# Expert masks tile by tile, and products of zeros in TensorE's waits from the attention's tail to the end

## The chip, the core and the metric

One Trainium2 chip, one core. The metric is the time of one execution in microseconds on the device; the values shown are single executions and their median. Before the change: 786.32, 784.47 and 784.85 us, median 784.85.

## What is computed

A block over 4 sequences of 256 tokens with 256 features, all in f32 at its borders (`x` is 4 x 256 x 256, so 1024 tokens):

```python
x = x + attn(gru(cond, x))          # a GRU over time, then causal attention with rotary positions,
                                    # 16 differential heads, RMS norm, output projection
h = cond2(x)                        # per sequence: 8 block sums, keys, softmax over blocks, projection,
                                    # added to x, layer norm with gamma and beta
idx = argmax(h @ router_w.T)        # one of 8 experts for each token
y = 0
for e in range(8):                  # weights ternary, activations rounded to 8 bits per token
    g, u = bitlinear(h, wg[e]), bitlinear(h, wu[e])
    d = bitlinear(relu(g) ** 2 * u, wd[e])
    y = y + where(idx == e, d, 0)
x = x + y
```

## The kernel before

The kernel is written engine by engine: one block of code for each of SyncE, GpSimd, ScalarE, VectorE and TensorE, each with its own order, joined by counting semaphores (`wait_ge` before, `then_inc` after). Nothing is scheduled by a tool: an engine runs its rows in the order of the text, and a wait stops everything behind it on that engine. Some 657 us are a loop over 32 blocks of 8 time steps, in which the recurrence and the attention of earlier blocks run side by side. Nothing of the change lies there.

What follows is the tail, in which all 1024 tokens are handled as 8 tiles of 128 (`NT = 8`, `half = 4`). PSUM has 8 banks of 128 x 512 f32: `bR bZ bN bS bA bO bP bM`. In order:

- **Normalisation** (L747 to L798, L1107 to L1109): squares on ScalarE, a product with a block matrix on TensorE (`variance`, L1478), root on ScalarE, reciprocal and multiplication on VectorE, four quarters. The last two quarters' variances stand behind the loop.
- **Output projection** (L1577) into `x1_banks`, the residual on VectorE (L1113), and sums over blocks of tokens (L1584). Tiles 0 to 3 need the first half of the normalised values (`an_rdy` 2), tiles 4 to 7 the second.
- **Block scores** (L1588), the softmax over blocks by one row (L1592, L1594 on TensorE, L1119 to L1140 on VectorE), and the second projection (L1597).
- **Layer norm** on VectorE, ScalarE and GpSimd (L1145 to L1163, L808, L640); TensorE has nothing to do until tile 0 is normalised (`y_rdy`).
- **Router** (L1607, L1613): for each tile two f32 transposes into `bR` or `bZ`, a copy by ScalarE (L813), and products with 8 columns into `bM`. VectorE (L1171 to L1178) makes the one-hot choice `ohb` from the logits, then quantises `y` to `nq` in three passes (L1181, L1185, L1189) and forms the scale factors (L1191 to L1198).
- **Masks** (`mask`, L1629): `ohT` is the choice, turned (L1620, copied by L817): 8 rows of 1024 tokens. One product with a selecting matrix spreads the row of one expert over 128 partitions, for half of the tokens (512 columns), and ScalarE copies it into `mb` (L821), which is laid out by expert, then token. So tile 0 can be masked only when all 8 experts' products for the first four tiles have been made and copied. The second half's 8 products stand in pairs before and among the first gate-and-up products (`second_masks`).
- **Experts**, per tile j: VectorE multiplies the turned inputs `nT` with the masks (`masked`, L1202) for both halves of the features; TensorE accumulates the 8 experts' gate and up products in one bank (`gate_up`, L1654: 16 products of 512 columns); ScalarE and VectorE form the hidden values and quantise them (`gated`, L1209 to L1220); TensorE turns them (`turn_hidden`, L1663), VectorE masks them again (`weighted`, L1202), TensorE multiplies down (`down`, L1673: 16 products of 256 columns), VectorE adds the residual (L1234) and SyncE stores.

TensorE's order over the tiles is software-pipelined by hand: gate_up(j + 1), turn_hidden(j), down(j - 1).

Of the kernel before, what the change touches and what calls it, by code (L numbers as in the profile page):

```python
# [13 lines left out]
P = 128  # L14
B, T, D = 4, 256, 256
KC = D // P
# [56 lines left out]
def adaln_attn_ffn(nc, x, cond, W_ih, W_hh, b_ih, b_hh, Wq, Wk, Wv, Wo, lq1, lk1, lq2, lk2, ln_w, ln_b,  # L73
                   rms_w, Wk2, Wo2, gamma, beta, router, wg, wu, wd, consts, out):
    with ExitStack() as ctx:
# [132 lines left out]
        mb = view(ar_gates, KC * TOK * 3 // 2, [E, TOK], BF16)  # L208
# [130 lines left out]
        mask_banks = ((bA, bO, bR, bZ), (bP, bM))  # L339
# [304 lines left out]
        def _(act):  # L644
# [171 lines left out]
            act.wait_ge(oht_mm, 1)  # L816
            a.copy(ohT[:], bP[0:E, 0:512].bitcast(BF16)).then_inc(oht_cp, 1)  # L817

            def mask(c):
                act.wait_ge(mb_mm, c + 1)  # L820
                a.copy(mb[:, c % E, (c // E) * 512:(c // E) * 512 + 512],  # L821
                       mask_banks[c // E][c % len(mask_banks[c // E])][:]).then_inc(mb_cp, 1)

            for c in range(E):
                mask(c)

            for i in range(NT // 2):
# [5 lines left out]
            def second_masks(j):  # L833
                for c in range(E // half):
                    mask(E + j * (E // half) + c)

            second_masks(0)
            for j in range(NT + 1):
# [7 lines left out]
                if j + 1 < half:  # L846
                    second_masks(j + 1)
# [10 lines left out]
        def _(dve):  # L858
# [321 lines left out]
            for j in range(NT):  # L1180
                TS(qall[:, j], y[:, j], sxq[:, 0, j:j + 1], 127.0, ALU.mult, ALU.min).then_inc(q_s, 1)  # L1181
            for h in range(2):
# [3 lines left out]
            for h in range(2):  # L1186
                tiles = slice(h * half, (h + 1) * half)
                dve.wait_ge(q_r, h + 1)
                TS(nq[:, tiles], qall[:, tiles], -MAGIC, None, ALU.add).then_inc(nq_rdy, 1)  # L1189

            link(TS(sxq[:, 1], amax[:], 1.0 / 127.0, None, ALU.mult))  # L1191
            link(TT(dtmp[:], wsc[:].rearrange("p (i e) -> p i e", i=3).unsqueeze(1).broadcast_to([P, NT, 3, E]),
                    oh[:].unsqueeze(2).broadcast_to([P, NT, 3, E]), ALU.mult))
            link(v.tensor_reduce(dsc[:], dtmp[:], AX_X, ALU.add))
            link(TT(hst[:, :, 2], dsc[:, :, 0], sxq[:, 1], ALU.mult))
            link(TT(hst[:, :, 3], dsc[:, :, 1], sxq[:, 1], ALU.mult))
            link(TT(hst[:, :, 0], hst[:, :, 2], hst[:, :, 2], ALU.mult))
            link(TT(hst[:, :, 3], hst[:, :, 0], hst[:, :, 3], ALU.mult))  # L1198
# [518 lines left out]
```

## Time and profile before

| | |
|---|---|
| median of 3 runs | 784.85 us (784.47 to 786.32) |
| the profiled execution | 785.23 us, of which the span from first to last instruction is 783.3 us |
| TensorE matmul, busy | 724.5 us, 92% |
| VectorE, busy | 647.0 us, 83% |
| ScalarE, busy | 481.6 us, 61% |
| GpSimd, busy | 309.5 us, 40% |
| mean granted TensorE clock | 0.957 |

The shares are means over a long loop and a short tail with other limits. The granted clock is a share of TensorE's full 2.4 GHz; 0.50 is its lower level, 1.2 GHz. A window row lists, for each engine, the time in which it had an instruction running; the granted clock stands behind the five engines. In the chain of waits each piece is a start, a length, the engine and the line; in the order of time, what stands in brackets is the idle time ahead of the piece and what ended it.

### The profile page before, as it was taken

The numbers are of one execution on the slowest core, as the hardware profiler recorded it, in microseconds if no ns is written. First come the engines' busy times: TensorE is split into PE (matmuls) and PEld (weight loads), VectorE is DVE, ScalarE is ACT, GpSimd is POOL, SyncE is SP. The second block draws the span as 40 slices with busy tenths as digits, with TensorE's granted clock in tenths as the row PEclk, the third lists the DMA queues.
The fourth block names the chain that finished last, engine by engine and source line by source line (L and its number), as shares of the span: only waits on it lengthen the run. The fifth ranks groups of instructions, "written<-read, shape, count | busy, mean of one in ns | idle before, by whom it ended". The sixth has DMA issues, their size and how long they took to land.

```text
span 783.3 us, 38703 instructions
## 1 busy us (share of the span) xinstructions
PE 724.5 (92%) x13003; PEld 644.2 (82%) x13003; DVE 647.0 (83%) x3677; ACT 481.6 (61%) x1921; POOL 309.5 (40%) x852
## 2 busy tenths in 40 slices
PE   5899999999999999999999999999999998628996
PEld 4568999999999999989999999999999985516463
DVE  4547888888888888899999999999899977657694
ACT  3535777777777777777777777776555555134320
POOL 6124445444454445444444444444444431021000
PEclk9999999999999999999999999999999998955897
DMA  7100000000000000000000000000000000000000
GB/s 246 34 3 3 18 14 27 13 13 13 13 14 13 13 13 13 13 16 3 18 13 13 13 13 13 13 13 3 3 2 0 0 1 1 1 0 1 0 24 32
DMA packets 13282, 13.23 MB, mean 17 GB/s; under 512 B 2380, under 2 KB 12584, under 8 KB 13224
## 3 DMA queue, kind: packets, MB, share of 16 engines
q1 hardware_dynamic: 13224, 12.49, 5.1%
q8 instruction: 33, 0.54, 0.3%
q14 instruction: 25, 0.20, 0.1%
HBM read 11.43 MB, written 1.05 MB: 16 GB/s over the span
## 4 chain that ended last, share of the span: by engine, by line
PE 74%; DVE 13%; issue 4%; ACT 4%; POOL 3%; SPq 1%; DVEq 0%; DMA 0%; POOLq 0%; ACTq 0%
PE bank_A L1452 9%; PE bank_M L1439 7%; PE bank_S L1439 5%; PE bank_R L1401 5%; PE bank_O L1464 5%; PE bank_Z L1383 5%; PE bank_N L1411 5%; PE bank_P L1425 4%; PE bank_R L1383 3%; PE bank_A L1455 3%; PE bank_O L1463 2%; PE bank_R L1350 2%; PE bank_Z L1654 2%; PE bank_R L1654 2%; DVE ar_x L1107 2%
## 5 line engine op out<-in xcount | busy, mean ns | idle before, releaser
L576 POOL TENSOR_TENSOR qb<-qT,cf 128x128 f32<-128x128 f32 x256 | 121.7, 476 | 149.6 <-DVE hp L984 133.9
L1452 PE MATMUL bank_A<-Cm,pr 128*128 128x64 f32 x768 | 127.9, 275 | 0.3 <-ACT As L716 0.3
L716 ACT COPY As<-bank_A 128x192 f32<-128x192 f32 (+1 forms) x256 | 88.5, 346 | 58.8 <-PE bank_A L1455 54.4
L1452 PEld LDWEIGHTS bank_A<-Cm,pr 128*128 128x128 f32 x768 | 105.9, 191 | 17.6 <-DVE Cm L1030 1.0
L1464 PE MATMUL bank_O<-As 128*128 128x64 f32 x512 | 92.4, 262 | 0.0
L1383 PE MATMUL bank_Z<-hp,whp 128*128 128x32 f16 x2048 | 91.8, 183 | 0.0
L1411 PE MATMUL bank_N<-hp,whp 128*128 128x16 f16 x2048 | 89.1, 173 | 0.0
L1401 PE MATMUL bank_R<-hp,whp 128*128 128x32 f16 x2192 | 79.6, 181 | 1.1 <-DVE hp L953 1.1
L1464 PEld LDWEIGHTS bank_O<-As 128*128 128x128 f32 x512 | 78.4, 193 | 0.2
L700 ACT ACTIVATE tz<-zsum 128x8 f32<-128x8 f32 x256 | 54.4, 212 | 38.5 <-DVE zsum L953 38.5
L702 ACT ACTIVATE d1h<-nsum 128x8 f32<-128x8 f32 x256 | 55.7, 218 | 32.0 <-DVE nsum L953 29.6
L1030 DVE TENSOR_TENSOR Cm<-selL,rl 128x64 f32<-128x64 f32 x256 | 73.4, 287 | 0.0
L1439 PE MATMUL bank_S<-ar_k,qb 128*128 128x128 f32 (+1 forms) x256 | 72.0, 363 | 0.4
L1439 PE MATMUL bank_M<-ar_k,qb 128*128 128x128 f32 (+1 forms) x256 | 72.3, 364 | 0.1
L1455 PE MATMUL bank_A<-cf,ar_v 128*128 128x128 f32 x256 | 71.5, 279 | 0.0
L953 DVE TENSOR_TENSOR_SCAN zsum<-d0z,bank_Z 128x24 f32<-128x24 f32 x256 | 51.5, 201 | 22.9 <-PE bank_Z L1383 18.8
L1043 DVE TENSOR_REDUCE AT<-om 128x8 f32<-128x64 f32 x256 | 69.1, 270 | 1.4
L1383 PEld LDWEIGHTS bank_Z<-hp,whp 128*128 128x128 f16 x2048 | 69.6, 96 | 0.0
L1411 PEld LDWEIGHTS bank_N<-hp,whp 128*128 128x128 f16 x2048 | 69.3, 96 | 0.0
L953 DVE TENSOR_TENSOR_SCAN nsum<-d0n,bank_N 128x48 f32<-128x48 f32 x256 | 63.9, 249 | 5.7 <-issue 0.7
L1401 PEld LDWEIGHTS bank_R<-hp,whp 128*128 128x128 f16 x2192 | 67.0, 96 | 1.9 <-DVE hp L953 1.4
L984 DVE TENSOR_TENSOR hp<-h,hp 128x8 f16<-128x8 f32 x256 | 44.8, 175 | 27.5 <-DVE h L953 0.3
(347 smaller groups left out, 2148.3 us busy)
## 6 DMA issues: line engine op xcount, KB each, us to landing
ar_att<-in_L_ffn_wg SPq DMA_DIRECT2D x8, 256.0 KB, 2.7
ar_att<-in_L_ffn_wu SPq DMA_DIRECT2D x8, 256.0 KB, 2.6
ar_att<-in_L_ffn_wd SPq DMA_DIRECT2D x8, 256.0 KB, 2.7
out<-ar_v SPq DMA_DIRECT2D x32, 32.0 KB, 1.8
xtb<-in_x SPq DMA_DIRECT2D x4, 224.0 KB, 4.3
ar_whh<-in_L_cond_W_hh SPq DMA_DIRECT2D x2, 384.0 KB, 3.3
ar_wih<-in_L_cond_W_ih SPq DMA_DIRECT2D x1, 768.0 KB, 4.4
cf<-in_consts SPq DMA_DIRECT2D x1, 507.0 KB, 6.5
```

Source lines behind the costliest of these rows:

```text
L576: g.tensor_tensor(qb[:, n % 4], qT[:, h, :, b].unsqueeze(1).broadcast_to([P, SM, U]), C["qmask"].unsqueeze(2).broadcast_to([P, SM, U]), AL ...
L716: a.copy(As[:, p, 0:w], bA[:, 0:w]).then_inc(at_cp, 1)
L953: scan = lambda o, d0, d1: nc.vector.tensor_tensor_scan(flat(o), flat(d0), d1, 0.0, ALU.mult, ALU.add)
L1030: TT(Cm[:, p], selL[:], rl[:, p:p + 1].broadcast_to([P, 64]), ALU.mult).then_inc(c_rdy, 1)
L1043: nc.vector.tensor_reduce(AT[:, h].rearrange("p (q b) -> p q b", b=B)[:, :, b], om[:, n % 2].rearrange("p h q -> p q h"), AX_X, ALU.add).t ...
L1383: last = mm(to[:, :, :, 0:2], w(g, m, k, wp), h[:, k, :, 1:3].unsqueeze(1).broadcast_to([P, wide // 8, B, 2]), start=False, stop=(k == KC ...
L1401: last = mm(copies(bR, wide // B)[:, :, o:o + B], w(0, m, k, wp), h[:, k, :, part].unsqueeze(1).broadcast_to([P, wide // B, B]), start=Fal ...
L1411: last = mm(bN[:, o:o + 24].rearrange("p (b d c) -> p b d c", d=2, c=3)[:, :, :, 0:2], w(2, m, k, wp), h[:, k, :, 1:3].unsqueeze(2).broadc ...
L1439: mm(bank[:, 0:L], qb[:, n % 4].rearrange("p h q -> p (h q)"), kT[:, h, b, 0:L], start=True, stop=False, skip_group_check=True)
L1452: mm(bA[:, c * 64:(c + 1) * 64], pr[:, n % 2, c * P:(c + 1) * P], Cm[:, n % 2], start=True, stop=True)
L1455: nc.tensor.transpose(bA[:, o:o + P], vT[:, h, b, L - P:L], ident).then_inc(at_mm, 1)
L1464: mm(bO[:, 0:64], As[:, n % 2, w:w + P], As[:, n % 2, w - 64:w], start=(L == P), stop=True).then_inc(o_mm, 1)
```

## The change

There are two parts, both in the tail.

**Masks by tile.** `mb` is laid out by tile, then expert. The turned choice is made and copied in two halves. One tile's masks are 8 products of 128 columns, four into each of two banks, and two copies by ScalarE. Tile 0's masks come first, then the first half of the turned inputs, then tile 1's; the masks of tile j + 2 stand ahead of gate_up(j + 1), and the second half of the turned inputs behind gate_up(0). VectorE quantises the first half of the tiles, masks tile 0, rounds the second half, masks tile 1, and only then forms the scale factors. `turn_hidden` for tiles 0 and 1 now waits also until the turned inputs are copied out of its bank.

**Products of zeros.** `keep_busy(n)` issues n bf16 products of 128 x 128 zeros with 128 x 512 zeros into a bank that holds nothing at that time. 146 of them stand at fourteen places. The first wait of all (`o_rd`) is new too: it holds TensorE until VectorE has read the attention's last result from `bO`.

```diff
-        mb = view(ar_gates, KC * TOK * 3 // 2, [E, TOK], BF16)
+        mb = view(ar_gates, KC * TOK * 3 // 2, [NT, E, P], BF16)
...
-        mask_banks = ((bA, bO, bR, bZ), (bP, bM))
+        mask_bank = lambda j, part: ((bA, bO) if j == 0 else (bP, bM))[part]
...
+            def turned_choice(h):
+                act.wait_ge(oht_mm, h + 1)
+                a.copy(ohT[:, h * 512:(h + 1) * 512], (bP, bM)[h][0:E, 0:256].bitcast(BF16)).then_inc(oht_cp, 1)
+            def mask_tile(j):
+                for part in range(2):
+                    act.wait_ge(mb_mm, 2 * j + part + 1)
+                    a.copy(mb[:, j, 4 * part:4 * part + 4].rearrange("p e t -> p (e t)"),
+                           mask_bank(j, part)[:]).then_inc(mb_cp, 1)
...
+            turned_choice(0)
+            mask_tile(0)
+            turned_pair(0)
+            turned_choice(1)
+            mask_tile(1)
+            turned_pair(1)
             for j in range(NT + 1):
...
-                if j + 1 < half:
-                    second_masks(j + 1)
+                if j == 0:
+                    turned_pair(2)
+                if j + 2 < NT:
+                    mask_tile(j + 2)
+                if j == 0:
+                    turned_pair(3)
...
+            for j in range(half):
+                scaled(j)
+            rounded(0)
+            for j in range(half, NT):
+                scaled(j)
...
-                    if j % half == 0:
-                        dve.wait_ge(mb_cp, E * (j // half + 1))
+                    dve.wait_ge(mb_cp, 2 * (j + 1))
...
+                if j == 0:
+                    rounded(1)
+                if j == 1:
+                    factors()
...
+            def keep_busy(n, bank=bO):
+                for _ in range(n):
+                    mm(bank[:], zeros[:, 0:P], zeros[:], start=True, stop=True, skip_group_check=True)
...
+            pe.wait_ge(o_rd, U * NBLK)
+            keep_busy(12)
             for c in range(2, 4):
                 variance(c)
+            keep_busy(20)
...
             for j in range(NT + lag):
+                if j == half:
+                    keep_busy(16)
...
             last.then_inc(key_mm, 1)
+            keep_busy(8)
             pe.wait_ge(key_sc, 1)
             nc.tensor.transpose(bA[0:1, 0:32], small[:, 4:5], ident[0:32, 0:32]).then_inc(sct, 1)
+            keep_busy(4)
             pe.wait_ge(sm_out, 1)
...
             last.then_inc(pj_mm, 1)
+            keep_busy(50)
...
                     last.then_inc(yt_mm, 1)
+                    if j < 2:
+                        keep_busy(2)
...
             last.then_inc(lg_mm, 1)
+            keep_busy(7)
...
+            def mask_tile(j):
+                if j == 0:
+                    pe.wait_ge(oht_cp, 1)
+                elif j == 1:
+                    pe.wait_ge(oht_cp, 2)
+                else:
+                    pe.wait_ge(mb_cp, 2 * j)
+                for part in range(2):
+                    for e in range(4):
+                        last = mm(mask_bank(j, part)[:, e * P:(e + 1) * P], eselb[:, 4 * part + e],
+                                  ohT[:, j * P:(j + 1) * P], start=True, stop=True)
+                    last.then_inc(mb_mm, 1)
...
+            keep_busy(4)
+            mask_tile(0)
+            keep_busy(5, bR)
+            turned_inputs(0)
+            mask_tile(1)
+            keep_busy(5, bR)
...
                 if j >= 2:
                     pe.wait_ge(ht_cp, j - 1)
+                else:
+                    pe.wait_ge(nt_cp, 2 * j + 2)
...
-            second_masks(0)
             gate_up(0)
+            turned_inputs(1)
             for j in range(NT + 1):
-                if j + 1 < half:
-                    second_masks(j + 1)
+                if j + 2 < NT:
+                    mask_tile(j + 2)
                 if j + 1 < NT:
                     gate_up(j + 1)
+                if j == NT - 1:
+                    pe.wait_ge(gu_rd, NT - 1)
+                    keep_busy(7, bR)
                 if j < NT:
                     turn_hidden(j)
+                if j == NT - 1:
+                    keep_busy(4, bR)
                 if j >= 1:
                     down(j - 1)
```

TensorE from the router's last product to the second gate-and-up, before (each row is a line, what it writes and reads, the size of one, and how many in a row; where three dots stand, the same row follows for the banks O, R, Z, A, O, R; `ar_v` is `nq`, `ar_cond` is `ohT`, `ar_gates` is `nm`):

```order
L1613 MATMUL bank_M<-rT,ar_gates 128x8 x4
L1620 MATMUL bank_P<-identb,ohb 8x128 x8
L1629 MATMUL bank_A<-ar_cond,eselb 128x512
...
L1629 MATMUL bank_Z<-ar_cond,eselb 128x512
L1640 MATMUL bank_N<-identb,ar_v 128x128 x8
L1640 MATMUL bank_S<-identb,ar_v 128x128 x8
L1629 MATMUL bank_P<-ar_cond,eselb 128x512
L1629 MATMUL bank_M<-ar_cond,eselb 128x512
L1654 MATMUL bank_R<-wT,ar_gates 128x512 x16
L1629 MATMUL bank_P<-ar_cond,eselb 128x512
L1629 MATMUL bank_M<-ar_cond,eselb 128x512
L1654 MATMUL bank_Z<-wT,ar_gates 128x512 x16
```

and in the changed kernel, whose line numbers are its own, from behind the router's last product to the first gate-and-up:

```order
L1497 MATMUL bank_O<-zeros 128x512 x7
L1656 MATMUL bank_P<-identb,ohb 8x128 x4
L1656 MATMUL bank_M<-identb,ohb 8x128 x4
L1497 MATMUL bank_O<-zeros 128x512 x4
L1669 MATMUL bank_A<-ar_cond,eselb 128x128 x4
L1669 MATMUL bank_O<-ar_cond,eselb 128x128 x4
L1497 MATMUL bank_R<-zeros 128x512 x5
L1679 MATMUL bank_N<-identb,ar_v 128x128 x8
L1669 MATMUL bank_P<-ar_cond,eselb 128x128 x4
L1669 MATMUL bank_M<-ar_cond,eselb 128x128 x4
L1497 MATMUL bank_R<-zeros 128x512 x5
L1698 MATMUL bank_R<-wT,ar_gates 128x512 x16
```

Eight products of 512 columns for experts have become two times four of 128 for one tile; one group of input transposes has moved behind the first gate-and-up, and zeros stand at four places.

VectorE from the choice to the first hidden tile in the changed kernel (`ar_x` is `qall`, `ar_gates` is `nm`):

```order
L1185 CAST ohb<-oh 128x64
L1189 TENSOR_SCALAR ar_x<-ar_k,sxq 128x256 x4
L1195 TENSOR_SCALAR ar_x<-ar_x 128x1024
L1197 TENSOR_SCALAR ar_v<-ar_x 128x1024
L1189 TENSOR_SCALAR ar_x<-ar_k,sxq 128x256 x4
L1218 TENSOR_TENSOR ar_gates<-ar_gates 128x1024 x2
L1195 TENSOR_SCALAR ar_x<-ar_x 128x1024
L1197 TENSOR_SCALAR ar_v<-ar_x 128x1024
L1218 TENSOR_TENSOR ar_gates<-ar_gates 128x1024 x2
L1201 TENSOR_SCALAR sxq<-amax 128x8
```

The masking of tile 0 (first L1218) stood behind all three passes over all eight tiles and behind the scale factors; now one half's three passes and the first pass of the other half stand ahead of it.

## Rows read from the trace of the kernel before

**Rows 1.** The page: TensorE's granted clock over the span, in 40 slices.
```profile
PEclk9999999999999999999999999999999998955897
```

**Rows 2.** Windows: busy PE, PEld, DVE, ACT, POOL, then granted clock, DMA.
```profile
37.40:40.80 3.40, 2.44 (x54) 1.96 (x53) 2.93 (x20) 2.00 (x8) 0.40 (x1) 1.00 0.03 7
41.00:43.00 2.00, 2.00 (x27) 1.45 (x24) 1.61 (x10) 0.55 (x3) 0.53 (x2) 0.50 0.00 0
658.90:668.80 9.90, 3.78 (x4) 1.17 (x4) 9.39 (x7) 5.40 (x9) 0.24 (x1) 0.67 0.00 0
703.30:714.30 11.00, 10.29 (x48) 9.40 (x48) 7.06 (x19) 4.40 (x12) 4.89 (x6) 0.50 0.00 1
714.30:724.80 10.50, 7.39 (x35) 3.32 (x35) 8.86 (x29) 6.98 (x14) 0.00 (x0) 0.50 0.01 2
725.00:730.00 5.00, 5.00 (x13) 1.72 (x12) 0.94 (x2) 0.80 (x2) 0.00 (x0) 0.50 0.00 0
730.00:735.00 5.00, 5.00 (x23) 1.93 (x22) 2.72 (x10) 1.76 (x4) 0.00 (x0) 0.97 0.00 0
```

**Rows 3.** The chain of waits, from the normalisation to the end.
```profile
663.92 3.27 DVE ar_x L1107
...
684.29 1.06 PE bank_S L1588 x4
...
690.56 2.09 PE bank_P L1597 x4
...
706.27 0.52 PE bank_R L1607 x2
706.79 0.65 PE bank_M L1613 x4
...
716.07 1.03 PE bank_P L1620 x8
...
722.83 0.53 ACT ar_gates L829
723.44 1.31 DVE ar_gates L1202 x2
724.80 6.34 PE bank_R L1654 x16
...
746.04 0.11 PE bank_N L1663 x2
...
747.90 3.45 PE bank_R L1654 x16
...
751.46 1.75 PE bank_A L1673 x16
...
772.08 3.60 PE bank_A L1673 x16
775.67 3.01 PE bank_O L1673 x16
```

**Rows 4.** TensorE in order of time: products that it waited for.
```profile
676.78 1.13 PE L1577 MATMUL bank_R<-wo,ar_att 128*128 128x256 f32 x4 [2.57 <-ACT ar_att L798]
...
687.46 0.21 PE L1592 MATMUL bank_A<-cf,small 32*1 32x32 f32 x1 [2.12 <-DVE small L1123]
689.03 0.63 PE L1594 MATMUL bank_O<-row,ones 1*128 1x32 f32 x2 [1.37 <-DVE row L1133]
...
703.32 0.69 PE L1607 MATMUL bank_R<-cf,ar_k 128*128 128x128 f32 x2 [10.69 <-DVE ar_k L1160]
...
716.07 1.02 PE L1620 MATMUL bank_P<-identb,ohb 128*8 128x128 bf16 x8 [1.91 <-DVE ohb L1178]
...
770.81 0.28 PE L1663 MATMUL bank_S<-identb,ar_cond 128*128 128x128 bf16 x2 [1.66 <-DVE ar_cond L1219]
```

**Rows 5.** VectorE in order of time: the logits, and the quantisation's last pass.
```profile
714.27 0.23 DVE L1171 COPY lg<-bank_M 128x64 f32<-128x64 f32 x1 [3.84 <-PE bank_M L1613]
...
719.24 1.29 DVE L1189 TENSOR_SCALAR ar_v<-ar_x 128x1024 bf16<-128x1024 f32 x2
```

More of the change, by code:

```diff
@@ L814, in _, with turned_pair @@
                        (bR, bZ)[j % 2][:, 0:256].rearrange("p (k t) -> p k t", k=KC)).then_inc(yt_cp, 1)
[L816 to L827, printed above, removed]
+            def turned_choice(h):
[6 more added lines that the diff above has]
+                           mask_bank(j, part)[:]).then_inc(mb_cp, 1)
+            def turned_pair(i):
                 act.wait_ge(nt_mm, i // 2 + 1)
@@ L1185, in _, with factors @@
                 TS(qall[:, tiles], qall[:, tiles], -128.0, MAGIC, ALU.max, ALU.add).then_inc(q_r, 1)
-            for h in range(2):
-                tiles = slice(h * half, (h + 1) * half)
                 dve.wait_ge(q_r, h + 1)
                 TS(nq[:, tiles], qall[:, tiles], -MAGIC, None, ALU.add).then_inc(nq_rdy, 1)
[L1191 to L1198, printed above, removed]
+            def factors():
+                link(TS(sxq[:, 1], amax[:], 1.0 / 127.0, None, ALU.mult))
+                link(TT(dtmp[:], wsc[:].rearrange("p (i e) -> p i e", i=3).unsqueeze(1).broadcast_to([P, NT, 3, E]),
+                        oh[:].unsqueeze(2).broadcast_to([P, NT, 3, E]), ALU.mult))
+                link(v.tensor_reduce(dsc[:], dtmp[:], AX_X, ALU.add))
+                link(TT(hst[:, :, 2], dsc[:, :, 0], sxq[:, 1], ALU.mult))
+                link(TT(hst[:, :, 3], dsc[:, :, 1], sxq[:, 1], ALU.mult))
+                link(TT(hst[:, :, 0], hst[:, :, 2], hst[:, :, 2], ALU.mult))
+                link(TT(hst[:, :, 3], hst[:, :, 0], hst[:, :, 3], ALU.mult))
+            for j in range(half):
[3 more added lines that the diff above has]
+                scaled(j)
             def masked(eng, dst, src, j, done):
-                eng.tensor_tensor(dst, src.unsqueeze(1).broadcast_to([P, E, P]), mb[:, :, j * P:(j + 1) * P],
+                eng.tensor_tensor(dst, src.unsqueeze(1).broadcast_to([P, E, P]), mb[:, j],
                                   ALU.mult).then_inc(done, 1)
@@ L1615, in _ @@
             last.then_inc(lg_mm, 1)
+            keep_busy(7)
             pe.wait_ge(oh_rdy, 1)
-            ohp = bP[0:E, 0:512].bitcast(BF16)
-            for j in range(NT):
-                last = nc.tensor.transpose(ohp[:, j * P:(j + 1) * P], ohb[:, j], identb[:])
-            last.then_inc(oht_mm, 1)
-            pe.wait_ge(oht_cp, 1)
-            def mask(c):
-                banks = mask_banks[c // E]
-                if c % E >= len(banks):
-                    pe.wait_ge(mb_cp, c - len(banks) + 1)
-                mm(banks[c % len(banks)][:], eselb[:, c % E], ohT[:, (c // E) * 512:(c // E) * 512 + 512],
-                   start=True, stop=True).then_inc(mb_mm, 1)
@@ L1632, in _ @@
-            for c in range(E):
-                mask(c)
-            for j in range(NT):
-                if j % 4 == 0:
-                    pe.wait_ge(nq_rdy, j // 4 + 1)
-                for k in range(KC):
-                    at = (j % 4 * KC + k) * P
-                    last = nc.tensor.transpose((bN, bS)[j // 4][:].bitcast(BF16)[:, at:at + P],
-                                               nq[:, j, k * P:(k + 1) * P], identb[:])
-                if j % 4 == 3:
-                    last.then_inc(nt_mm, 1)
+            for h, bank in enumerate((bP, bM)):
+                ohp = bank[0:E, 0:256].bitcast(BF16)
+                for j in range(half):
+                    last = nc.tensor.transpose(ohp[:, j * P:(j + 1) * P], ohb[:, h * half + j], identb[:])
+                last.then_inc(oht_mm, 1)
@@ new lines, in turned_inputs @@
+            def turned_inputs(h):
+                pe.wait_ge(nq_rdy, h + 1)
+                for j in range(half):
+                    for k in range(KC):
+                        at = (j * KC + k) * P
+                        last = nc.tensor.transpose((bN, bS)[h][:].bitcast(BF16)[:, at:at + P],
+                                                   nq[:, h * half + j, k * P:(k + 1) * P], identb[:])
+                last.then_inc(nt_mm, 1)
+            keep_busy(4)
+            mask_tile(0)
+            keep_busy(5, bR)
```

11 lines of the change are left out of this document (2 added, 9 removed).

## The prediction

> **What bounds the kernel now.** I read the page's line of granted clock first, then the stages by windows, then the chain of waits through the tail, then what ended TensorE's idle times. The clock line [rows 1] stands at 9 (full, 2.4 GHz) until its last seven slices, which read 8955897: that is the tail after the attention, from about 659 us on, and everything the diff touches lies in it. The windows [rows 2] show the tail at half clock (0.50, which is 1.2 GHz) from 703.3 to past 730, though TensorE counts as busy for 10.29 of 11.00 us in the router's stretch and for all 5.00 us of 725 to 730. So in the tail a busy TensorE is not a fast one.
>
> What the low level costs is read from equal shapes in the chain [rows 3]: a pair of f32 products with 256 columns takes 1.06 at 684.29 and 2.09 at 690.56; sixteen bf16 products of 512 columns take 6.34 in the first gate-and-up and 3.45 in a later one; sixteen of 256 take 1.75 at 751.46 and 3.60 at 772.08. Twice, nearly. One 512-column product is thus 3.45 / 16 = 0.216 at 2.4 GHz and about 0.43 at 1.2. That is the price of one added product of zeros.
>
> The places where TensorE waits [rows 4] are the ones that the change fills: 2.57 before the second half of the output projection, 2.12 before the score transpose, 1.37 before the softmax weights are spread, 10.69 before the router's transposes, 1.91 before the choices, 1.66 before the last hidden tile. None of these waits is shortened by the fill itself. The gain can only come from products that then run at 2.4 GHz, and from the new order in which tile 0 no longer waits for the masks of four tiles.
>
> **The change part by part**, in signed microseconds of the end.
>
> 1. *Normalisation, 659 to 677.* VectorE's four reciprocals (3.27 each, [rows 3]) set the end here, so faster variance products gain nothing. At 2.4 GHz the fills fit: from about 659.2, 12 x 0.216 = 2.6, the variance products 1.9 (half of the 3.78 busy in the window from 658.9 [rows 2]), 20 x 0.216 = 4.3, four projection tiles at about 1.0 each, 16 x 0.216 = 3.45: TensorE is free at about 676.2, and the second half begins at 676.78 [rows 4]. But the mean clock of that window was 0.67: it had fallen when the attention ran out. With the first 4 us at 1.2 GHz the fills lose 2.0, of which 1.4 is slack (0.8 before the first projections, whose inputs are there at 668.8, where that window ends, and 0.6 before the second half): +0.6; with 6 us +1.6. Bounds 0 and +1.6, taken +0.4.
> 2. *Scores and softmax, 684 to 693.* Eight and four products (1.7 and 0.9) fit into the waits of 2.12 and 1.37 [rows 4]. The projection after them should take 1.06, not 2.09: -1.0, which VectorE's next step waits for directly. Bounds: nothing, if the fill does not hold the clock, and -1.4, if the small product ahead of it halves too.
> 3. *Fifty products under the layer norm.* 50 x 0.216 = 10.8 against a wait of 10.69 [rows 4]: +0.1. This is the closest fit of all: at 1.2 GHz they would need 21.6.
> 4. *Router, 703.3 to 714.3.* Per tile 0.52 for two transposes and 0.65 for the f32 products with 8 columns, 1.17 on TensorE [rows 3], all at 1.2 GHz. At 2.4 that is about 0.6, less than the rate at which the other engines deliver tiles. The floor is VectorE, which stood idle for 3.84 before it took the logits at 714.27 [rows 5]: it cannot take them earlier than 710.43, so -3.85 is the end on the good side. The clock will hardly hold for all eight tiles: after two pairs of zeros the loop consists of transposes and 8-column products, and between 37.4 and 40.8 a mix of transposes and 8- to 32-column products, busy 2.44 of 3.40, ended in 0.50 [rows 2]. If the clock falls after half of the tiles, four tiles at 1.17 remain and the gain is about 2.1. Taken -2.8.
> 5. *Choice to the end of gate-and-up 0.* Before: from 716.07 to 731.14, 15.1. The order is new here (the section on the change shows it): two half copies of the choices, masks of tile 0 only, half of the quantised rows, then tile 0.
>  - At 2.4 GHz throughout, counted from the choice: transposes 0.45 (8 at 0.055, as in the two for 0.11 [rows 3]), four zeros 0.86, masks of tile 0 0.45, five zeros 1.08, the input transposes 0.45, ScalarE's copy 0.53, VectorE's masking 1.31 [rows 3]: 5.2; meanwhile TensorE waits for the second choice copy, then masks of tile 1 and five zeros: gate-and-up at 6.1 and, at 3.45, done at 9.6: -5.5. VectorE's half of the quantisation is no limit: all of it ended at 720.53 [rows 5], 4.5 after the choice; half is about 2.3.
>  - At 1.2 GHz throughout: seven zeros after the logits take 3.0 where the wait is 1.91, so the choice's transposes start 1.1 late; then 1.03, 1.7, 0.86, 2.15, 0.83, copies 0.53 twice, 0.86, 2.15: gate-and-up at 11.9. Warming inside it, as before, it takes between 3.45 and 6.34; at 5.6, done at 17.5: +2.4.
>  - Zeros are dense 512-column work like that under which the clock came back before (within gate-and-up 0: 0.50 until 730, 0.97 after [rows 2]). I take the clock to be low at the choice and back by the masks of tile 0: start at 8.3, done at 11.8: -3.3.
> 6. *The eight tiles after that.* TensorE bounds this stretch and goes on doing so: a period is 3.45 + 0.11 + 1.75 = 5.31 now. The masks of tiles 2 to 7 move into it, 1024 columns each, about 0.45 to 0.5: six are +2.9; the second half's input transposes +0.45; three mask pairs that stood there before (about 0.5 each) go, -1.5. +1.9. ScalarE copies them (about 1 us a tile) while TensorE multiplies; VectorE's scale factors and second rounding move behind its masking of tiles 0 and 1 and are covered by gate-and-up 0.
> 7. *The last two tiles.* Before, 3.60 + 3.01 at mostly 1.2 GHz; with seven zeros before and four after the last transposes (1.5 in a wait of 1.66, 0.9 before the masked tile is there) 1.75 + 1.75: -3.1. Nothing else gates them: VectorE has masked the last tile while the one before it multiplies.
>
> Sum: +0.4 - 1.0 + 0.1 - 2.8 - 3.3 + 1.9 - 3.1 = **-7.8**. Against the profiled execution (785.23) that is 777.4; its own time is 0.38 above the median of the runs (784.85), so for a median: **777.0 us**.
>
> A rule weighed: the router's stretch stayed at 0.50 for 11 us of transposes and narrow products [rows 2]. The Trainium skill says, in "TensorE: Matmul & The Clock Gate", Part 4 (PE-mode transpose), that transposes do not count as activity that brings the full clock. By that rule only the zeros could bring it back in part 5, where transposes and masks cut them into short groups, and the sum would be that of rival B below; the trace agrees as far as it goes, but cannot tell the transposes from the 8-column products beside them.
>
> **Rivals.**
>
> A. *The clock holds through router and choice.* For: the fills leave no long idle time. Against: the stretch from 37.4. Sum: 0 - 1.0 + 0.1 - 3.85 - 5.5 + 1.9 - 3.1 = -11.5, **773.4**.
>
> B. *The clock falls in the router and stays low until gate-and-up 0.* Then the zeros there (7, 4, 5 and 5) run at 0.43 each and stand in front of real work: +0.4 - 1.0 + 0.1 - 2.8 + 2.4 + 1.9 - 3.1 = -2.1, **782.8**. For: the router's products are as narrow as before, and from 714.3 to 724.8 the transposes and 8-row masks left the clock at 0.50 [rows 2]. Against: before, TensorE idled there; now dense products fill it.
>
> C. *Products of zeros do not count as work for the clock*, so that the change does not do what it says. The place that decides is the wait under the layer norm: 50 x 0.43 = 21.6 against 10.69, +10.9; the fills of part 1 add 12, 20 and 16 at 0.43 with variance 3.8 and projections about 7.5 from 659.2 to 691, +14. About **810**, slower from the point at which TensorE is still at 1.2 GHz when it begins the fifty. Against: gate-and-up's left operands are seven eighths zeros (masked tokens), and the clock rose under them.
>
> **Numbers.** A measurement can tell 0.3%, 2.4 us. The forecast (low at the choice, back before gate-and-up) 0.50; A 0.20; B 0.25, spread from 780.5 to 785, half of it inside 2.4 us; C 0.05. Faster 0.50 + 0.20 + 0.13 = 0.83, same 0.12, slower 0.05. The range from 773.0 to 783.0 takes in the forecast and A and the better half of B.
>
> **What would show it.** Right: granted clock 1.00 from 690 to the router, L1628 near 1.06, the fifty products ending with the first normalised tile, the last two down products at 1.75 each, gate-and-up 0 in about 3.5. Wrong in part 4 or 5: 0.50 between the choice and gate-and-up, zeros of 0.43 with VectorE or ScalarE waiting behind them. Wrong altogether: the fifty at 0.43. Wrong in part 6: a period well over 5.8 because masks wait for their two banks.

## The result, and the profile after

The changed kernel takes **778.93 us** (median of 4 runs, 778.45 to 780.00) against 784.66 (4 runs, 784.46 to 786.32) before: ratio 0.9926 with an interval of 0.9907 to 0.9944, so 5.7 us less. 777.0 was forecast, with a range from 773.0 to 783.0. The profiled execution took 778.74, its span is 777.0.

The page's line of TensorE's granted clock, which answers to [rows 1]: the fall over the last slices is nearly gone.

```profile
PEclk9999999999999999999999999999999999989999
```

Windows of the changed kernel (columns as in [rows 2]): the late normalisation, then the score stage, the router, the choice, gate-and-up 0, and the experts.

```profile
658.90:668.80 9.90, 8.97 (x39) 4.07 (x39) 8.92 (x7) 5.44 (x9) 0.24 (x1) 1.00 0.00 0
685.70:689.00 3.30, 2.97 (x8) 1.04 (x8) 0.71 (x4) 1.75 (x3) 0.56 (x1) 0.50 0.00 0
705.50:712.10 6.60, 6.52 (x54) 5.77 (x54) 5.99 (x18) 3.42 (x10) 3.82 (x5) 1.00 0.01 1
712.10:720.40 8.30, 6.73 (x51) 3.49 (x52) 7.08 (x21) 3.90 (x8) 0.00 (x0) 1.00 0.00 0
720.40:724.10 3.70, 3.70 (x22) 1.80 (x21) 3.20 (x10) 0.40 (x2) 0.00 (x0) 1.00 0.02 4
735.00:770.00 35.00, 34.67 (x241) 21.14 (x241) 30.22 (x82) 10.29 (x25) 0.00 (x0) 1.00 0.07 22
```

The router's stretch stood at 0.50 before and is at 1.00 now, and so is the choice and the first gate-and-up. One stretch went the other way than foreseen: 685.7 to 689.0, among the block scores, is at 0.50, as it nearly was before (0.54), though zeros fill it now.

The chain of waits of the changed kernel, which answers to [rows 3] (line 1497 is the products of zeros):

```profile
664.39 3.27 DVE ar_x L1114
...
682.31 2.14 PE bank_M L1613 x20
...
684.76 1.06 PE bank_S L1617 x4
...
686.16 3.12 PE bank_O L1497 x7
...
692.06 1.69 PE bank_P L1628 x4
693.75 7.82 PE bank_O L1497 x31
701.62 4.05 PE bank_O L1497 x18
...
720.57 3.45 PE bank_R L1698 x16
724.03 0.45 PE bank_S L1679 x8
724.47 0.32 PE bank_P L1669 x4
724.80 0.22 PE bank_M L1669 x4
...
768.28 0.60 SPq L333
...
769.55 1.83 DMA out<-ar_v
```

Two things are new in it: zeros are on the chain (3.12 for seven of them, so about 0.45 each and at 1.2 GHz, then 7.82 + 4.05 for 49), and at the end SyncE's issue and the landing of a store, on a kernel that ended in TensorE and VectorE before.

TensorE in order of time (columns as in [rows 4]): the score transpose, then around the choice and at the end.

```profile
689.21 0.18 PE L1622 MATMUL bank_A<-cf,small 32*1 32x32 f32 x1
...
713.87 0.39 PE L1656 MATMUL bank_P<-identb,ohb 128*8 128x128 bf16 x4 [0.38 <-DVE ohb L1185]
...
717.02 0.61 PE L1679 MATMUL bank_N<-identb,ar_v 128*128 128x128 bf16 x8
718.77 0.39 PE L1669 MATMUL bank_P<-ar_cond,eselb 8*128 8x128 bf16 x4 [1.14 <-ACT ar_cond L819]
...
719.32 1.25 PE L1497 MATMUL bank_R<-zeros 128*128 128x512 bf16 x4
720.41 3.62 PE L1698 MATMUL bank_R<-wT,ar_gates 128*128 128x512 bf16 x16
...
767.40 1.92 PE L1719 MATMUL bank_A<-wT,ar_x 128*128 128x256 bf16 x16
769.16 1.91 PE L1719 MATMUL bank_O<-wT,ar_x 128*128 128x256 bf16 x16
```

VectorE in order of time, which answers to [rows 5]: taking the logits, masking tile 0, and the last residual.

```profile
712.08 0.23 DVE L1178 COPY lg<-bank_M 128x64 f32<-128x64 f32 x1 [0.51 <-PE bank_M L1647]
...
718.28 1.29 DVE L1218 TENSOR_TENSOR ar_gates<-ar_gates 128x1024 bf16<-128x1024 bf16 x2 [0.91 <-ACT ar_gates L831]
...
771.50 0.48 DVE L1250 SCALAR_TENSOR_TENSOR ar_v<-bank_O,hst,ar_in 128x256 f32<-128x256 f32 x1 [1.66 <-DMA out<-ar_v]
```

VectorE's wait for the logits is 0.51 for 3.84. Its last residual now waits 1.66, and for a store: the result lies in two buffers, and tile 7 can't write until tile 5 has left its own.

**By stage.** The same points of the program in each profiled execution, as differences in us of start times. "Scores" runs from the second half of the output projection to VectorE's first step after the second projection; "router" from there to the taking of the logits; "choice" to the start of gate-and-up 0; "gu 0" to ScalarE's first relu; "tiles" to its last; "last" to the last residual; "end" to the end of the span, which is given to a tenth, so that "end" is good to 0.05.

| | scores | router | choice | gu 0 | tiles | last | end |
|---|---|---|---|---|---|---|---|
| before | 15.89 | 21.60 | 10.53 | 6.37 | 36.15 | 11.39 | 4.59 |
| the change | 16.54 | 18.29 | 8.33 | 3.65 | 38.59 | 8.85 | 5.50 |
| e1 masks only | 15.89 | 21.60 | 7.44 | 6.39 | 38.58 | 10.13 | 5.28 |
| e2 zeros only | 15.89 | 19.52 | 10.85 | 3.66 | 36.15 | 8.88 | 5.42 |
| e3 no score fill | 15.90 | 19.88 | 10.04 | 3.66 | 38.58 | 8.87 | 5.48 |
| e4 no router fill | 16.82 | 19.60 | 11.47 | 3.65 | 38.58 | 8.86 | 5.45 |
| e5 44 for 50 | 15.97 | 19.28 | 9.68 | 3.66 | 38.58 | 8.87 | 5.44 |
| e6 eight results | 14.70 | 18.14 | 8.34 | 3.65 | 38.58 | 8.46 | 5.82 |
| e7 trimmed choice | 14.69 | 18.14 | 7.01 | 5.34 | 38.59 | 8.87 | 5.47 |
| e8 bridge | 16.48 | 19.39 | 9.41 | 3.65 | 38.59 | 8.86 | 5.46 |
| e9 two queues | 17.21 | 18.77 | 10.31 | 3.65 | 38.59 | 8.47 | 3.56 |
| e10 router, every tile | 14.70 | 18.81 | 8.33 | 3.66 | 38.59 | 8.86 | 5.47 |
| e11 trim and stores | 15.98 | 19.34 | 7.65 | 4.91 | 38.59 | 8.46 | 3.57 |
| e12 block sums | 15.08 | 18.15 | 9.46 | 3.66 | 38.58 | 8.47 | 3.62 |

Between before and the change the differences are +0.65, -3.31, -2.20, -2.72, +2.44, -2.54 and +0.91, together -6.77; with +0.47, by which the second half of the projection starts later, the span is 6.3 shorter. The +0.47 is there at the second reciprocal already (663.92 in [rows 3], 664.39 here), and at VectorE's last steps of the loop ahead of it, where nothing was changed: it is scatter between two executions.

### The profile page after: what moved, and what is told of

Read it like the earlier page. It is cut to its first block, busy times and chain, and to the rows that moved or that the text cites. A ratio compares the mean times of both kernels' runs of the same rounds, so it can differ in the third digit from the quotient of the medians.

```text
span 777.0 us, 39092 instructions
## 1 busy us (share of the span) xinstructions
PE 741.7 (95%) x13190; PEld 653.2 (84%) x13197; DVE 647.9 (83%) x3677; ACT 482.0 (62%) x1922; POOL 309.3 (40%) x852
## 4 chain that ended last, share of the span: by engine, by line
PE 77%; DVE 12%; issue 4%; ACT 3%; POOL 2%; SPq 1%; DMA 1%; DVEq 0%; POOLq 0%; ACTq 0%
PE bank_A L1471 9%; PE bank_M L1458 7%; PE bank_S L1458 5%; PE bank_R L1420 5%; PE bank_O L1483 5%; PE bank_Z L1402 5%; PE bank_N L1430 5%; PE bank_P L1444 4%; PE bank_R L1402 3%; PE bank_A L1474 3%; PE bank_O L1482 2%; PE bank_R L1369 2%; PE bank_O L1497 2%; PE bank_Z L1698 2%; DVE ar_x L1114 2%
```

## The experiments

**e1 and e2: each part alone.** e1 is the change with no zeros:

```diff
             def keep_busy(n, bank=bO):
-                for _ in range(n):
-                    mm(bank[:], zeros[:, 0:P], zeros[:], start=True, stop=True, skip_group_check=True)
+                return
```

> The change without any product of zeros: only the masks by tile and the new order. Theory (the clock carries the gain): the tail stays at 0.50 from the scores to gate-and-up 0 as before; the choice stage gains about 3.7 from the order (gate-and-up 0 can begin some 5 us after the choice and not 8.8, but takes 6.3 at the low clock), the eight tiles lose the 2.4 that the trace of the changed kernel shows (36.2 against 38.6 from the end of gate-and-up 0 to the end of gate-and-up 7), and the end stays at 0.50: about -1.3, 783.4 us. Rival (the order carries the gain, the zeros only heat): about 779, as the whole change.

784.14 (10 runs), ratio 0.9997 [0.9977, 1.0016]. A window of it, from the score stage to within the first gate-and-up:

```profile
687.50:728.50 41.00, 22.64 (x100) 16.13 (x101) 26.84 (x87) 12.33 (x26) 8.85 (x10) 0.50 0.00 1
```

The new order brings gate-and-up 0 forward by 3.1 (7.44 for 10.53), and the masks that now stand among the tiles take 2.4 of it back (38.58 for 36.15).

e2 is the kernel before, masks and order as they were, with the zeros at the corresponding places:

```diff
+            pe.wait_ge(o_rd, U * NBLK)
+            keep_busy(12)
             for c in range(2, 4):
                 variance(c)
+            keep_busy(20)
...
             last.then_inc(pj_mm, 1)
+            keep_busy(50)
...
             last.then_inc(lg_mm, 1)
+            keep_busy(7)
...
             last.then_inc(oht_mm, 1)
+            keep_busy(4)
             pe.wait_ge(oht_cp, 1)
...
                     last.then_inc(nt_mm, 1)
+            keep_busy(5, bM)
```

Where dots stand, the zeros are at the places that they have in the change; beside the masks are five and not ten.

> The kernel before with products of zeros in the same waits (12, 20, 16, 8, 4, 50, 2, 2, 7, 4, 7, 4; five instead of ten beside the masks, in a bank free there), the masks left as they were. Theory: router -4.5, choice to the end of gate-and-up 0 about -3.7 (ScalarE's eight mask copies, 4 us, still stand in front of tile 0), no loss in the eight tiles, end -1.6, score stage and layer norm +1.9 as in the changed kernel: about -8, 777 us, which is better than both parts together. Rival (the order is needed for the gain): 781 or more.

778.99 (4 runs), ratio 0.9924 [0.9894, 0.9954]: the whole gain. Its first gate-and-up, TensorE in order of time:

```profile
724.69 3.63 PE L1672 MATMUL bank_R<-wT,ar_gates 128*128 128x512 bf16 x16 [0.84 <-DVE ar_gates L1202]
```

It starts late (10.85, as before) and takes 3.63 for 6.34, and its tiles take 36.15. The masks by tile move about 2.4 us from ahead of the first tile to between the tiles, where TensorE is the bound; alone or with the zeros they gain nothing that can be measured. The zeros carry the gain.

**e3 and e4: which zeros.** e3 leaves out the eight and four among the scores, e4 the two pairs in the router and the seven behind it.

```diff
             last.then_inc(key_mm, 1)
-            keep_busy(8)
             pe.wait_ge(key_sc, 1)
...
-            keep_busy(4)
             pe.wait_ge(sm_out, 1)
```

> The change without the eight and the four products in the score stage. Theory: there the clock had fallen before they began, so they ran at 0.43 and were in the way: without them the score stage is 0.6 shorter (8.4 from the key products to the end of the second projection, not 9.0), but the fifty then begin at 0.50 for longer than they do now and the first router transpose is later behind them: between 0 and +1.2 against the change, 779 to 780. Rival (they hold the clock there): the second projection and the router at 0.50, +3 or more.

780.77 (9 runs), ratio 0.9949 [0.9929, 0.9969]. The second projection, TensorE in order of time:

```profile
692.17 2.08 PE L1626 MATMUL bank_P<-wo2T,attr 128*128 128x256 f32 x4 [0.90 <-DVE attr L1147]
```

It takes 2.08 as before, and the fifty that follow begin at 1.2 GHz and end late: the first router transpose comes 12.53 after VectorE's step, for 11.72 in the change and 10.65 before. By the medians the fill among the scores is worth about 2 us, though the two intervals overlap a little. In the profile the scores are 0.64 shorter without it; the router's stage is 1.6 longer and the choice 1.7, where the clock was at 0.50 from 711.7 to 718.5.

```diff
                     last.then_inc(yt_mm, 1)
-                    if j < 2:
-                        keep_busy(2)
...
             last.then_inc(lg_mm, 1)
-            keep_busy(7)
```

> The change without the two pairs between the first router transposes and without the seven behind the logits. Theory (they hold the clock through router and choice): granted clock 0.50 in the router or the choice, gate-and-up 0 later by 2 to 4 us, 781 to 783. Rival (the fifty make the router late, its tiles are then all there and TensorE runs through them without a pause, and that alone holds the clock): clock 1.00 through, 0 to 0.9 faster than the change, 778 to 779.

782.51 (10 runs), ratio 0.9986 [0.9962, 1.001]. A window, from within the router to ahead of gate-and-up 0:

```profile
708.20:721.90 13.70, 10.75 (x54) 7.54 (x53) 7.45 (x26) 3.45 (x8) 0.21 (x1) 0.51 0.00 1
```

These eleven products are worth about 3.6 us (782.51 less 778.93), though they lie in waits or beside them. Without them the zeros of the choice run at half speed in front of real work, and the choice takes 11.47 for 8.33. With them the clock fell in the router in other profiles too, but it came back sooner: it was at 0.50 from 709.7 to 716.5 in e2, and here for nearly all of the 13.7 us shown.

**e5: forty-four for fifty** (`keep_busy(44)` under the layer norm).

> The change with 44 products under the layer norm and not 50. In the trace of the changed kernel they end 1.2 late, since some of them ran at the low clock. Theory: the lateness costs at most the 0.5 that VectorE waited for the logits; with the tiles no longer there ahead of it, TensorE follows VectorE's pace through the router, does less per microsecond, and the clock falls in the router more often: between -0.5 and +2.5 against the change, the profiled router not shorter than the changed kernel's 6.6 by more than it starts earlier. Rival (the late first transpose is passed on to the end): 1.2 faster than the change, 777.7.

779.06 (6 runs), ratio 0.9922 [0.9893, 0.995], the same as the change. The first transpose was on time (10.66 for 11.72), but the logits came later (19.28 in all for 18.29): the clock fell at 707.9 and did not in the change, so this pair of profiles can't price the lateness. The profiles of e6 and e7 can, where the transposes were on time and the clock held: 18.14. So the late end of the fifty, which looks like a loss of 1.1 in the chain, costs about 0.15: the tiles that wait meanwhile are taken up without a break.

**e6 and e9: the last stores.** e6 gives the result eight buffers, so that no residual waits for a store:

```diff
-        res = view(ar_v, 2 * D + NT * D // 2, [2, D])
+        res = view(ar_att, 0, [NT, D])
...
-                if j >= 2:
-                    dve.wait_ge(stored[j % 2], 16 * B * (j // 2))
-                STT(res[:, j % 2], (bA, bO)[j % 2][:, 0:D], hst[:, j, 2:3], x1[:, j], ALU.mult, ALU.add).then_inc(
+                STT(res[:, j], (bA, bO)[j % 2][:, 0:D], hst[:, j, 2:3], x1[:, j], ALU.mult, ALU.add).then_inc(
```

> The change with eight result buffers and not two (in the space of the normalisation's input, free by then), so that the last residual need not wait for the store of the tile two before it. Theory (SyncE is the new limit: it issues four stores for each tile at about 0.6 us, 2.4 in all, and the last two tiles follow each other closer than that): the last residual begins 0.5 earlier, the end moves by 0 to 0.2, 778.7 to 779. Rival (the buffer is the limit): 0.5 faster.

777.85 (6 runs), ratio 0.9909 [0.988, 0.9938]. The last residual comes 0.39 earlier, and the end 0.32 later behind it: almost nothing. SyncE's own row in e6, in order of time, tells why:

```profile
765.85 6.97 SPq L333 DMA_DIRECT2D out<-ar_att  x11
```

Eleven issues in 6.97 are 0.63 each, four for a tile, 2.5 us; the last two residuals are 1.74 apart. So the stores of tile 6 are still being issued when tile 7 is ready.

e9 has e6's edit and lets ScalarE, which has nothing left to do, issue half of the last two tiles' stores:

```diff
-                for b in range(B):
+                for b in range(B if j < NT - 2 else 2):
                     sp.dma_start(out[b, 32 * j:32 * j + 32, :], res[b:P:B, j, :]).then_inc(stored[j % 2], 16)
...
+            for j in range(NT - 2, NT):
+                act.wait_ge(res_rdy, j + 1)
+                for b in range(2, B):
+                    act.dma_start(out[b, 32 * j:32 * j + 32, :], res[b:P:B, j, :]).then_inc(stored[j % 2], 16)
```

> The change with eight result buffers (as in e6) and, for the last two tiles, two of the four stores issued by ScalarE, which has nothing left to do, and two by SyncE. Theory: the end is set by SyncE, which issues four stores one behind the other at about 0.6 us each after the last residual; with the second queue the stretch from the last residual to the end of the span falls from 5.82 (e6) to about 4.6 us, and with the residual at about 8.4 after the last relu the sum of both goes from 14.3 to about 13. Rival: the transfers themselves or their landing set it, and two queues change nothing (5.5 to 5.8). Time by the theory about 1.2 us below e6, 776 to 777.

Both queues at the end of e9, and the last residual, in order of time:

```profile
772.61 4.45 SPq L333 DMA_DIRECT2D out<-ar_att  x7
...
774.21 3.12 ACTq L865 DMA_DIRECT2D out<-ar_att  x4
775.44 0.48 DVE L1252 SCALAR_TENSOR_TENSOR ar_att<-bank_O,hst,ar_in 128x256 f32<-128x256 f32 x1 [1.26 <-PE bank_O L1721]
```

From the last residual to the end 3.56 for 5.82 (4.6 was expected): the last issue ends 1.41 behind the residual (at 777.33; 775.44 + 0.48 = 775.92) for 3.66 in e6 (772.82; 769.16). SyncE's issue set the end, not the transfer. The Trainium skill says, in "DMA: Bandwidth & Descriptors", Issuing engines are not separate DMA queues, that initiating on several engines saves only the issuing time, "which is usually small relative to the DMA itself". Here it was not small: 2.26 us saved, beside 1.8 from issue to landing of one store.

The time did not follow: 778.55 (5 runs), ratio 0.992 [0.9903, 0.9937], where 776 to 777 was expected. In this kernel's five executions the mean granted clock was 0.985 to 0.989, in e6's six 0.990 to 0.994; its profile has the clock low in the scores (17.21) and from 712.5 to 719 (choice 10.31). Why is not known: e9 was measured on another chip than e6, and its edit changes nothing ahead of the first tile's residual. The shorter end itself came again in e11 (3.57) and e12 (3.62).

**e7: fewer zeros in the choice.**

```diff
-            keep_busy(4)
+            keep_busy(2)
             mask_tile(0)
-            keep_busy(5, bR)
+            keep_busy(1, bR)
             turned_inputs(0)
             mask_tile(1)
-            keep_busy(5, bR)
```

> The change with 2, 1 and 0 products of zeros in the choice stage and not 4, 5 and 5. In the trace of the changed kernel, masks of tile 0 were ready to begin 0.6 earlier, the turned inputs 0.8 earlier and gate-and-up 0 1.0 earlier than the zeros ahead of them ended. Theory (at the full clock these zeros stand in front of real work): 1.0 to 1.8 faster than the change where the clock holds, about 777.5. Rival (they are what holds the clock in the choice): 0.50 in the choice or in gate-and-up 0, 1 to 3 slower than the change.

777.31 (6 runs), ratio 0.9909 [0.9879, 0.9939]. TensorE in e7, in order of time:

```profile
716.93 5.30 PE L1697 MATMUL bank_R<-wT,ar_gates 128*128 128x512 bf16 x16 [0.34 <-DVE ar_gates L1218]
```

Gate-and-up 0 starts 1.3 earlier and now waits for VectorE's masking and not for zeros; but the clock falls inside it (0.55 from 717.3 to 720.9) and it takes 5.30 for 3.62. In the change the last five zeros stand in front of it for 0.8 to 1.0 us (718.28 + 1.29 = 719.57, and it starts at 720.41 by the order of time, 720.57 by the chain). They cost about what they give. That e7's median is lower can't be put down to the edit: in its profile the stages ahead of it were shorter as well (14.69 and 18.14).

**e8: zeros ahead of the wait between the block sums and the keys** (`keep_busy(4)` ahead of the wait for `bs_cp`).

> The change with four more products of zeros ahead of the copy that the key products wait for (a wait of 0.3): 0.9 us of zeros, 0.5 of it in the way. The clock fell in the changed kernel behind 2.1 us of products with four columns and the key products, before the eight zeros had begun. Theory: with zeros there it holds through the score stage, the stage from the key products to the second projection's end takes 7.4 and not 9.0, and the first router transpose is not late: key products +0.5, then -1.6 and -1.1, of which the router passes on all but 1.2: about 1 faster than the change, 778. Rival (it falls all the same, one stretch later): 0.5 to 1 slower than the change.

779.31 (8 runs), ratio 0.9927 [0.9901, 0.9954]. The profile has the clock falling at 685.7 as in the change, about a microsecond after these four zeros had begun: filling the idle 0.32 there did not keep it.

**e10: zeros in every tile of the router.**

```diff
-                    if j < 2:
-                        keep_busy(2)
+                    keep_busy(2 if j < 2 else 1)
```

> The change with one product of zeros behind each of the router's tiles 2 to 7 too (six products, 1.3 us at the full clock). Theory: where the clock falls inside the router (as in e2, e3, e4, e5 and e8, at 707.9 to 711.8), it is the stretch of transposes and 8-column products without zeros that lets it go; with a zero product in every tile it stays at 1.00 to the choice, the logits come 6.6 to 7.5 us after the first transpose and gate-and-up 0 about 8.3 later. Rival: six more products only delay the tiles, the logits come 8 us or more after the first transpose, whatever the clock. Time about equal to the change or up to 1 us less by the theory, 1 to 2 us more by the rival.

778.64 (5 runs), ratio 0.9927 [0.991, 0.9944], no change. Its router, as a window:

```profile
702.00:710.50 8.50, 8.31 (x62) 6.56 (x61) 7.65 (x19) 5.02 (x13) 5.50 (x7) 1.00 0.00 1
```

The clock held through router and choice (8.33), as the theory had it (but so it did, without the six, in the change, e6 and e7, so one profile doesn't show that they hold it), and the logits came 8.15 after the first transpose, as the rival had it: six zeros delay what they protect. Against kernels whose clock held here without them (18.14 in e6 and e7) the stage is 0.67 longer.

**e11: e9 and e7 together.**

> The change with fewer zeros in the choice (2, 1 and 0 for 4, 5 and 5, as in e7), eight result buffers and two store queues (as in e9). If the three gains are separate and the clock does not fall for want of the zeros: 1.3 us from the earlier first gate-and-up, 0.4 from the residual and 0.9 to 1.2 from the stores, together 2.5 to 3 us below the change, about 776. Rival: the trimmed choice lets the clock fall inside gate-and-up 0 (5.3 for 3.65), which gives the 1.3 back; then about 777.5.

777.13 (5 runs), ratio 0.9892 [0.9872, 0.9911]. Gate-and-up 0 took 4.91, so the rival was right for the trimmed choice a second time; last and end are those of e9.

**e12: zeros among the narrow products of the block sums**, on top of e9:

```diff
                     for k in range(KC):
                         last = mm(bs[:, k, :, t], x1[:, t, k * P:(k + 1) * P], C["selb"], start=True, stop=True)
+                    if j >= NT:
+                        keep_busy(1)
```

> The kernel of e9 (eight result buffers, two store queues) with one product of zeros behind the block sums of each of tiles 4 to 7 (four products, 0.9 us at the full clock). In the profiles of the change and of e2, e4, e5, e8, e9 and e11 the clock fell at 684 to 686, about a microsecond behind twenty products of 4 columns in a row; in those of e6, e7 and e10, with the same code there, it held. Theory: that row of narrow products is what lets it go; with zeros among them it stays at 1.00 from 677 to the router, the second half of the projection to VectorE's next step takes 15.6 us (7.5 + 0.9 + 7.2) against 17.2 in e9 and 14.7 where it held by itself, and the time is 0.5 to 1.5 below e9, 777 to 778. Rival: it falls all the same, the stage takes 16.5 to 18, and the time is 0.5 to 1 above e9.

776.34 (6 runs), ratio 0.9893 [0.9876, 0.9909], 2.2 below e9. TensorE in e12 in order of time, and two windows:

```profile
681.48 1.53 PE L1615 MATMUL bank_M<-cf,ar_in 128*128 128x4 f32 x12
682.86 0.38 PE L1499 MATMUL bank_O<-zeros 128*128 128x512 bf16 x1
683.08 0.50 PE L1615 MATMUL bank_M<-cf,ar_in 128*128 128x4 f32 x4
...
690.50 1.13 PE L1632 MATMUL bank_P<-wo2T,attr 128*128 128x256 f32 x4 [0.90 <-DVE attr L1151]
```

```profile
677.00:698.00 21.00, 19.21 (x104) 12.13 (x105) 10.42 (x43) 1.98 (x4) 0.58 (x2) 1.00 0.00 1
...
710.00:713.50 3.50, 3.50 (x15) 1.41 (x14) 3.23 (x13) 0.57 (x1) 0.00 (x0) 0.51 0.00 0
```

The second projection is at 1.13, as foreseen for the change, and the stage took 15.08 (15.6 was expected, with 17.2 where the clock falls); in the choice the clock fell all the same (the second window). But e6, whose block sums have no zeros among them, shows the same stretch alike:

```profile
677.00:698.00 21.00, 19.10 (x102) 12.04 (x102) 10.65 (x43) 1.98 (x4) 0.73 (x2) 1.00 0.00 1
```

The mean granted clock of e12's six executions is 0.993 to 0.996, against 0.985 to 0.989 in e9's five, but 0.990 to 0.994 in e6's six; and e9 was measured on another chip than e6 and e12. Against the kernel before on their own chip, the intervals of e9 and e12 overlap, and e11, without zeros among the block sums, has nearly the same ratio (0.9892 for 0.9893). So the theory agrees with what was seen, and that these four zeros hold the clock is not shown. Its median is the lowest, about 2.6 us under the change, of which 1.9 is the shorter end with two queues; the intervals of the two meet at the edge (up to 0.9909 here, from 0.9907 there).

## Why the prediction was right, and where it was wrong

The sign and the cause were right, and the size within 2 us: no wait became shorter through a fill, and the gain is the time of real products at 2.4 GHz (e2 against e1). That the sum came so close is in part luck: steps 2, 6 and 7 came out worse than forecast by 3.7 together, the others better by 2.6. Of the signs that it named for being right, the last two products (1.75 each) and the first gate-and-up were seen. Three were not: the second projection took 1.69 and not 1.06, the clock was at 0.50 from 692.5 to 695.9, and the fifty ended late. By its parts:

1. **Normalisation**, +0.4: measured nothing. From VectorE's first reciprocal to the second half of the projection it is 16.94 before (659.84 to 676.78) and 16.94 after (660.31 to 677.25). The clock stood at 1.00 from 658.9 to 668.8 in this execution; in the profile of e12 it fell to 0.50 at 659, and the stretch took 16.95 all the same.
2. **Scores**, -1.0: measured **+0.65**, and this step failed. It said that the eight and four "fit into the waits", at 0.216 each. They ran at about 0.45 because the clock had fallen just before they began, at 685.7, behind twenty products of 4 columns (682.31 for 2.14) and the four key products. So the score transpose came 4.45 after the key products' start (689.21 less 684.76), for 3.17 before (687.46 less 684.29), 1.28 late; faster products behind it gave back 0.63. Its bounds, nothing to -1.4, left out a loss. In the profiles of e6, e7 and e10 the same code kept 1.00 and gained 1.2 (14.70), as forecast.
3. **Fifty products**, +0.1: the first transpose came 1.07 later, because some of the fifty ran at 1.2 GHz after step 2. The price on the path was about nothing: the stage with the router took 18.29 against 18.14 where the transposes were on time and the clock held (e6 and e7).
4. **Router**, -2.8 (with step 3, -2.7): measured -3.31 with step 3. The mechanism was right, and the floor nearly reached: 0.51 is left of VectorE's wait of 3.84. "The clock will hardly hold for all eight tiles" was wrong for the profiled execution and right for seven others: with the same two pairs of zeros it fell between 707.9 and 712.5 in the profiles of e2, e3, e5, e8, e9, e11 and e12, and held in those of the change, e6 and e7.
5. **Choice and gate-and-up 0**, -3.3: measured -4.92, and the step that missed is the clock. The forecast took it as low at the choice; it was full, so rival A's branch was the one seen here. A's 9.6 from the choice's transposes to the end was 10.2 (713.87 to 720.41 + 3.62): VectorE had masked tile 0 at 5.7 and not 5.2, and the masks of tile 1 waited 1.14 for ScalarE's copy.
6. **Tiles**, +1.9: measured +2.44. The turned inputs cost 0.45 as forecast. Three of the six groups of masks stand where three pairs stood before, and cost as much. The other three cost 0.65 each, by the starts of gate-and-up products one tile apart (741.74 to 747.71 is 5.97; without masks, before, 747.73 to 753.04 is 5.31): 2.0, where the forecast's 2.9 less 1.5 left 1.4.
7. **Last two tiles**, -3.1: measured **-1.63**. Both products took 1.75 each by the spacing of their starts, as forecast. "Nothing else gates them" was wrong: the residual waited 1.66 for a store and the end behind it grew by 0.91. At half clock a tile took 3.0 to 3.6, at full clock 1.75, and SyncE needs 2.5 for four issues. e6 and e9 show it: with two queues the end is 3.56.

Of the rivals, C is out: the fifty ran mostly at 0.22 and the clock held under them. B's price (782.8) is about what e4 costs (782.51), the kernel without the zeros in the router and ahead of the choice. A's clock held in router and choice in the profiled execution, and most of what its time missed by lies in steps 2 and 7 (3.1 of 4.7).

The rule on transposes, weighed in the prediction, cannot be settled from here. The router's transposes and 8-column products, with the two pairs of zeros near their head, ran at 1.00 for 6.6 us in the change, and the clock fell under them in seven profiles; they stand beside each other in all of them, and no kernel had either alone.

**What stays open.** Why the same code holds the clock in one execution and loses it in another: among the scores it fell in the profiles of the change, e2, e4, e5, e9 and e11 and held in those of e6, e7 and e10, with the same instructions up to there. The Trainium skill says, in "TensorE: Matmul & The Clock Gate", Part 1 (The HAM clock gate), that one kernel shows different numbers of slow products from run to run. What the executions here show agrees: the mean granted clock of e8's eight was 0.985 to 0.996, and the execution with the lowest took longest (782.78), that with the highest shortest (776.28). So one profile doesn't rank these kernels, and the stages of one profile aren't a median's. Whether the block sums' few columns, their f32 or their number have a part in the fall was not tried: no kernel changed them alone.

## What to carry to other kernels

- Where a short stage runs at half clock though TensorE counts as busy, zeros in its waits can bring the real products to full speed. They are cheapest while the clock is up: once it is lost they take twice as long and stand in front of the work, as the eight among the scores did. Read the clock ahead of the place, too, and not only the wait.
- Zeros on the path cost what they take: ask of each group which wait covers it at either clock, and whether what follows can catch up, as the router did behind the fifty.
- A stage that becomes faster shows the next queue: count the store issues of a tile against the time of a tile, and read the last rows of the store queue before calling the end free.

## What had not been expected of the hardware

- Products of zeros alone brought the granted clock back: in e3 it was at 0.50 when the fifty began and at 1.00 from 698.1 on, and it stayed there to the end of them.
- TensorE can be busy with its own rows when the clock falls: in e9 it was busy for all of the 5.2 us from 680.0 to the fall at 685.2, and in e8 four zeros in the last microsecond ahead of the fall did not prevent it.
- SyncE takes 0.63 us for each 32 KB store that it issues, and with eight of them behind one another at the end the queue held the span up: giving four to ScalarE took off 2.26.
